# The second expert stage's norm, routing and scatters get other units in the attention's turns

## What was changed

What a turn carries is spread over three turns instead of two. The norm stays in the turn with D even, with later units: power at 6, shift at 9, normalising at 10 and 11, high half at 16, low half at 17. In the next turn (D odd) the rows are transposed at 2, copied at 4, multiplied with the router at 13, and the experts chosen at 14 to 23. In the third turn (D even, which also has the next group's norm) come `either`, the ranks and the places, at 0 to 7, and four scatters at 10, 13, 16, 18; the other four at 5, 16, 18, 20 of the turn after. The last group differs: its transposes and router product come at 20 to 22 of its norm's turn (turn 17), and choice, ranks and places together in turn 18, while all eight scatters of group 5 go in turn 17. The waits that guard the shared bank move along. The diff, its core:

```diff
@@ -1328,6 +1328,7 @@
     SCALE = HD ** -0.5
     PACK = 32
     RMS_EPS = 1e-6
+    SEND_AT = {0: (10, 13, 16, 18, 19, 20, 22, 23), 4: (5, 16, 18, 20)}
 
     with ExitStack() as ctx:
         nm = Names(nc, ctx, tag)
@@ -1477,11 +1478,15 @@
 
 
             if not routed or D is None or D < 2:
-                return None, None, None, None
+                return None, None, None, ()
             g = D // 2 - 1
             if D % 2 == 0:
-                return g, None, None, g - 1 if g else None
-            return None, g, g if g + 1 < routed else None, None
+                if g == 0:
+                    return g, None, None, ()
+                return g, None, g - 1, (g - 1, 0, 8 if g + 1 == routed else 4)
+            if g + 1 == routed:
+                return None, g, g, ()
+            return None, g, None, (g - 1, 4, 8) if g else ()
 
...
-                    if norms is not None and u == 3:
+                    if norms is not None and u == 6:
...
-                    if sends is not None and u in (17, 18, 20, 22):
-                        scatter(sends, (17, 18, 20, 22).index(u))
-                    if sends_on is not None and u in (5, 16, 18, 20):
-                        scatter(sends_on, 4 + (5, 16, 18, 20).index(u))
+                    if sends and u in SEND_AT[sends[1]] and sends[1] + SEND_AT[sends[1]].index(u) < sends[2]:
+                        scatter(sends[0], sends[1] + SEND_AT[sends[1]].index(u))
...
                     if norms is not None:
-                        if u in (6, 7):
-                            normalise(norms, (0, 1) if u == 6 else (2, 3))
-                        if u == 8:
+                        if u in (10, 11):
+                            normalise(norms, (0, 1) if u == 10 else (2, 3))
+                        if u == 16:
...
-                        if u == 14:
-                            a.wait_ge(n_xT_in_psum, norms + 1)
-                            nc.scalar.activation(ew.xT[:, norms].rearrange("p a n -> p (a n)"), m16[1], ACT.Copy).then_inc(n_xT_ready, 1)
+                    g = routes if u == 4 and places is None else norms if u == 21 and norms == routed - 1 else None
+                    if g is not None:
+                        a.wait_ge(n_xT_in_psum, g + 1)
+                        nc.scalar.activation(ew.xT[:, g].rearrange("p a n -> p (a n)"), m16[1], ACT.Copy).then_inc(n_xT_ready, 1)
...
-                if u == 5:
+                if u == 9:
                     dve.wait_ge(n_rstd_ready, g + 1)
...
-                if u == 10:
+                if u == 17:
                     dve.wait_ge(n_hi, g + 1)
...
             def route_part(g, u):
 
-                tiles = slice(g * TG, (g + 1) * TG)
-                if u == 3:
...
-                if u == 4:
...
-                if u == 5:
+                if u == 14:
+                    take_logits(g)
+                if u == 15:
+                    first_expert(g)
+                if u == 17:
...
+                if u == 21:
+                    without_first()
+                    greatest(1, rest)
+                if u == 22:
+                    equals(1, rest)
+                    counts()
+                if u == 23:
+                    firsts(1)
+
+            def place_part(g, u):
+
+                if u == 0:
+                    mark_either(g)
+                if u == 4:
+                    take_ranks(g)
+                if u == 5:
+                    place_pairs(g)
                 if u == 7:
-                    own.settle()
...
-                if u == 9:
+                    number_rows(g)
+
+            def last_part(g, u):
+
+                if u == 3:
+                    take_logits(g)
+                if u == 7:
+                    first_expert(g)
+                    counts()
+                    firsts(0)
+                if u == 8:
+                    without_first()
                     greatest(1, rest)
                     equals(1, rest)
-                if u == 10:
+                if u == 9:
                     counts()
                     firsts(1)
-                if u == 12:
...
+                if u == 10:
+                    mark_either(g)
                 if u == 14:
...
-                    last.then_inc(ranks_taken, 1)
+                    take_ranks(g)
                 if u == 15:
...
+                    place_pairs(g)
                 if u == 17:
...
+                    number_rows(g)
 
...
-                    if routes is not None:
+                    if routes is not None and places is None:
                         route_part(routes, u)
+                    if places is not None and routes is None:
+                        place_part(places, u)
+                    if places is not None and routes is not None:
+                        last_part(places, u)
...
-            def bank_free(A, C, D):
...
-                    if routes is not None and u == 2:
-                        if C is not None:
-                            pe.wait_ge(qmT_ready, C * 2 + 2)
-                        else:
-                            pe.wait_ge(o_weighted, D * 2 + 1)
-                        router_product(routes)
+                    if u == 2 and routes is not None and places is None:
+                        pe.wait_ge(qmT_ready, C * 2 + 2)
+                        transpose_x(routes)
+                    if u == 2 and places is not None and routes is None:
+                        pe.wait_ge(qmT_ready, C * 2 + 2)
+                        ranks(places)
+                    if norms is not None and norms == routed - 1:
+                        if u == 20:
+                            pe.wait_ge(o_weighted, C * 2 + 1)
+                            transpose_x(norms)
+                        if u == 22:
+                            router_product(norms)
                     if (u == 5 and D is not None) or (u == 17 and C is not None):
                         b, half = (D, 1) if u == 5 else (C, 0)
                         pe.wait_ge(oT_copied, (b * 2 + half + 1) * 2)
@@ -2128,7 +2187,11 @@
                             if C is not None:
                                 pe.wait_ge(qmT_ready, C * 2 + 2)
                             if routes is not None:
-                                pe.wait_ge(logits_taken, routes + 1)
+                                pe.wait_ge(n_xT_ready, routes + 1)
+                                if places is not None:
+                                    pe.wait_ge(logits_taken, routes + 1)
+                            elif places is not None:
+                                pe.wait_ge(ranks_taken, places + 1)
                             pe.wait_ge(o_weighted, D * 2 + 1)
                         else:
                             if D is not None:
@@ -2170,18 +2233,18 @@
                         for j in range(2):
                             last = nc.tensor.transpose(m_ps[:, 0, j * P:(j + 1) * P], on[:, j].rearrange("p h d -> p (h d)"), ident[:])
                         last.then_inc(onT_in_psum, 1)
-                    if norms is not None and u == 13:
-                        bank_free(A, C, D)
-                        transpose_x(norms)
                     if routes is not None and u == 13:
-                        bank_free(A, C, D)
-                        ranks(routes)
+                        bank_free(A, D)
+                        if places is None:
+                            router_product(routes)
+                        else:
+                            ranks(routes)
                     if u == 15 and D is not None:
                         pe.wait_ge(onT_ready, D + 1)
-                        if norms is not None:
-                            pe.wait_ge(n_xT_ready, norms + 1)
                         if routes is not None:
-                            pe.wait_ge(ranks_taken, routes + 1)
+                            pe.wait_ge(logits_taken, routes + 1)
+                            if places is not None:
+                                pe.wait_ge(ranks_taken, routes + 1)
                         if A is not None:
                             pe.wait_ge(v_taken, A * 2 + 2)
                         for j in range(2):
```

More of the change, by code:

```diff
@@ new lines, in take_ranks, with place_pairs @@
+            def take_ranks(g):
+                dve.wait_ge(ranks_in_psum, g + 1)
+                own.mark(nc.vector.tensor_tensor(base[:], c_ps[:, 0:TG], ew.run[:].unsqueeze(1).broadcast_to([P, TG, E]), ALU.add))
+                own.settle()
+                nc.vector.tensor_tensor(ew.run[:], ew.run[:], c_ps[:, TG], ALU.add).then_inc(ranks_taken, 1)
+            def place_pairs(g):
+                nc.vector.tensor_reduce(n_words[:, g % 2, :, 0], rest[:], op=ALU.add, axis=AX.X)
+                dve.wait_ge(ranks_taken, g + 1)
+                own.mark(nc.vector.tensor_tensor(placed[:], chosen[:], base[:].unsqueeze(1).broadcast_to([P, 2, TG, E]), ALU.mult))
@@ L1881, in route_part, with number_rows @@
+            def number_rows(g):
+                own.settle()
```

(5 more changed lines are left out.)

47 lines of the change are left out of this document (21 added, 26 removed).

## The computation

```python
def _L0_ffn_ref(x, router_w, experts_bias, w1, w3, w2, sw1, sw3, sw2):
    ...
    logits = xf @ router_w.T + experts_bias
    rw, sel = jax.lax.top_k(logits, K)                    # K = 2 of E = 8
    rw = jax.nn.softmax(rw.astype(jnp.float32), axis=-1)
    ...
def _L0_attn_ref(x, Wq, bq, Wk, bk, Wv, bv, Wo, bo, head_norm_w, lq1, lk1, lq2, lk2):
    ...                                                   # 16 heads, two maps each, rotary
    a1 = jax.nn.softmax(s1, axis=-1)                      # causal
    a2 = jax.nn.softmax(s2, axis=-1)
    attn = a1 - lam[None, :, None, None] * a2
    out = jnp.einsum('bhqk,bhkd->bhqd', attn, v)
    out = out * jax.lax.rsqrt(jnp.mean(out * out, axis=-1, keepdims=True) + EPS)
    ...
x = x + 0.5 * _L0_ffn_ref(_layernorm(x), ...)
x = x + _L0_attn_ref(_layernorm(x), ...)
x = x + 0.5 * _L0_ffn_ref(_layernorm(x), ...)
...
```

## Where the time went without the edit

| | us |
|---|---|
| median of 3 runs | 1402.62 (1399.84 to 1404.45) |
| the profiled execution | 1404.28, of which span 1402.6 |
| TensorE busy | 1121.4 |
| VectorE busy | 1004.1 |
| GpSimd busy | 870.2 |
| ScalarE busy | 728.4 |
| row maxima, line 1784 (384 instructions) | 261.3 busy, 111.0 idle before them |
| exponentials, line 1636 (384) | 227.4 busy, 187.8 idle before them |

### Profiler output for the unedited kernel

The page is one execution under the profiler, slowest core; times in us unless marked ns, Lnnn a source line. Parts: engine busy times, 40 slices in busy tenths (PEclk is TensorE's granted clock), DMA queues, the critical chain, the costliest instruction groups (busy, mean ns, idle before and its releaser), DMA issues. The chain is left out here.

```text
span 1402.6 us, 32749 instructions
## 1 busy us (share of the span) xinstructions
PE 1121.4 (80%) x11701; PEld 836.3 (60%) x11701; DVE 1004.1 (72%) x2586; ACT 728.4 (52%) x1311; POOL 870.2 (62%) x1041
## 2 busy tenths in 40 slices
PE   2845993689999888888889888678992796999788
PEld 1524772456666666666666665446772584777667
DVE  6864784587786878787887866377784865788773
ACT  4722553456665666656665666244551553344164
POOL 4774774246665767777776767452774333888742
PEclk9877997589999999999999999589996797999989
DMA  8114331001010111011011100042332100000001
GB/s 245 46 48 120 107 89 47 23 24 25 24 25 24 34 30 31 18 28 32 21 34 30 26 22 11 8 147 58 106 89 89 62 1 0 1 1 1 1 16 45
DMA packets 63883, 62.76 MB, mean 45 GB/s; under 512 B 10992, under 2 KB 53392, under 8 KB 63344
## 3 DMA queue, kind: packets, MB, share of 16 engines
q1 hardware_dynamic: 54288, 39.66, 10.8%
q0 software_dynamic: 9440, 21.02, 4.4%
HBM read 28.10 MB, written 24.17 MB: 37 GB/s over the span
## 5 line engine op out<-in xcount | busy, mean ns | idle before, releaser
L1784 DVE TENSOR_REDUCE diff_q_pack<-diff_s_ps 128x2 f16<-128x512 f32 (+1 forms) x384 | 261.3, 692 | 111.0 <-PE diff_s_ps L2011 109.9
L1636 ACT ACTIVATE diff_prob<-diff_st_ps 128x512 f32<-128x512 f32 x384 | 227.4, 601 | 187.8 <-PE diff_st_ps L2028 186.1
L1569 POOL TENSOR_SCALAR_AFFINE_SELECT diff_prob<-diff_prob 128x256 f32<-128x256 f32 (+1 forms) x384 | 187.2, 493 | 165.2 <-ACT diff_prob L1636 161.9
L397 POOL DMA_INDIRECT exp_ys<-moe_y_sb,moe_dest x156 | 150.4, 964 | 98.4 <-ACT moe_y_sb L507 72.2
L2011 PE MATMUL diff_s_ps<-diff_k_one,diff_qT 128*128 128x128 f16 (+1 forms) x1024 | 153.6, 254 | 0.0
L2028 PE MATMUL diff_st_ps<-diff_qmT,diff_k_one 128*128 128x256 f16 (+1 forms) x1024 | 150.6, 250 | 2.7 <-ACT diff_prob L1636 2.5
L2051 PE MATMUL diff_ot_ps<-diff_prob,diff_v 128*32 128x128 f32 x3072 | 127.8, 285 | 17.6 <-POOL diff_prob L1569 10.1
L1536 POOL TENSOR_TENSOR diff_rms<-diff_ms,all_neghalf 128x8 f32<-128x8 f32 x64 | 105.3, 1646 | 5.1 <-DVE diff_ms L1808 5.1
L2051 PEld LDWEIGHTS diff_ot_ps<-diff_prob,diff_v 128*32 128x32 f32 x3072 | 74.7, 111 | 54.4 <-issue 24.1
L2011 PEld LDWEIGHTS diff_s_ps<-diff_k_one,diff_qT 128*128 128x128 f16 x1024 | 93.3, 102 | 22.2 <-issue 4.0
L2342 POOL TENSOR_TENSOR lin_y<-lin_state,lin_qT 128x512 f32<-128x512 f32 x64 | 82.0, 1282 | 17.7 <-DVE lin_state L2485 15.9
(11 more groups left out here) (354 smaller groups left out, 3160.4 us busy)
## 6 DMA issues: line engine op xcount, KB each, us to landing
moe_xg<-exp_xs SPq DMA_DIRECT2D x78, 130.0 KB, 2.2
diff_k_one<-diff_kT SPq DMA_DIRECT2D x128, 64.0 KB, 2.0
diff_yg<-exp_ys SPq DMA_DIRECT2D x14, 256.0 KB, 2.9
ffn_yg<-exp_ys SPq DMA_DIRECT2D x6, 512.0 KB, 5.1
exp_ys<-moe_y_sb,moe_dest POOLq DMA_INDIRECT x156
all_x<-in_x SPq DMA_DIRECT2D x4, 512.0 KB, 5.9
moe_up<-in_w SPq DMA_DIRECT2D x16, 128.0 KB, 3.3
out<-all_x SPq DMA_DIRECT2D x8, 256.0 KB, 2.3
```

Source lines behind the costliest of these rows:

```text
L397: nc.gpsimd.indirect_dma_start(out=ew.ys, out_offset=bass.IndirectOffsetOnAxis(ap=dest[:, s, j:j + 1], axis=0), in_=y_sb[:, s % YR, j], in ...
L1569: nc.gpsimd.affine_select(out=pr, in_=pr, compare_op=ALU.is_ge, fill=0.0, base=0, pattern=[[0, n], [1, P]], channel_multiplier=-1).then_in ...
L1636: nc.scalar.activation(prob[:, u % RING], st_ps[:, u % 2], ACT.Exp, scale=SCALE).then_inc(exp_ready, 1)
L1784: nc.vector.tensor_reduce(q_pack[:, par, j, m0:m0 + n, 3 * HD], s_ps[:, u % 2].rearrange("p (m k) -> p m k", m=n), op=ALU.max, axis=AX.X, ...
```

## Forecast, written ahead of the run

No engine is full; TensorE, busy 80%, loses time to waits and half clock in attention turns. Gains 5.4 + 22.5 + 3.5 + 0.4 + 0 + 0.5 = 32.3 us off 1402.6 give 1370, range 1359 to 1385.

## On the chip

Change in run time: -2.3%.

The kernel after takes 1369.89 us (median of four runs, 1367.67 to 1371.85) for 1403.53 of the kernel before (median of four, 1399.84 to 1409.44): a ratio of 0.977, 95% interval 0.974 to 0.979. The forecast was 1370. The profiled execution has a span of 1370.0 us for 1402.6, so the two traces can be compared with each other and with the medians.

What follows compares the result with a forecast made beforehand.

Steps and rivals of the forecast that it cites:

- Norm turns: Attention turns with D even, carrying a norm: 40.77 us to 36.3, a gain of 4.5 (3.3 to 5.0) each.
- wait, ranks and `ranks_taken`: Norm turn, early units: `n_rstd` wait gone -0.8, rank products at unit 2 +0.2, TensorE's `ranks_taken` wait at unit 5 +0.1.
- The 0.2 for the unseen: Norm turn: an allowance of +0.2 us in the sum for costs not foreseen.
- Routing turns: Attention turns with D odd: 37.85 us to 37.2, a gain of 0.7 (-0.3 to 1.8) each.
- The -0.4 for the `logits` operation and the overlap at unit 10: Routing turn: unit 3's operation that held the `oT` copy, and the choice's overlap with the rotary sum, go: -0.4 us.
- The 0.8 for `first_expert`: Routing turn, unit 15: two VectorE operations in a back-to-back row beside GpSimd's differences cost +0.8 us (0.4 to 1.2).
- Turn 16: The routing turn without a new batch, 31.18 us: a gain of 0.4 us.
- The terms -2.0 and +2.3: Turn 17: output product's wait and slow transposes go, -2.0 us; two more scatters between GpSimd's selects, +2.3; net 0.
- A: Rival, chance 0.15: both turn kinds come down near turn 4, norm 35.9 and routing 36.3 us; 1361 us in all.
- B: Rival, chance 0.21: half given back through VectorE held beside GpSimd (1.2 and 2.2 us cases) and new waits; 1385 us.
- C: Rival, chance 0.04: something else, say the `kT` copy, ends the wait at unit 15 as late; 1400 us.
- D: Rival, chance 0.04: the `xT` copy's wait moves along, TensorE idles at unit 5 and its clock falls; 1416 us.

Runs made afterwards that it cites:

- both experiments on the wait: Kernel before, once without the `xT` transposes, copy and waits (1379.2 us), once with 20 identity transposes ahead of TensorE's wait at unit 15 (1394.7 us).
- its experiment: Kernel after with `first_expert` of the routing turns moved from unit 15 to 17: 1363.6 us, a routing turn 36.22 us for 37.28.
- the norm put back: Kernel after with the norm's steps back at units 3 to 10, transposes left in the next turn: 1385.3 us.

## Looking back

### Why the prediction came out

The time was right, 1370 for 1369.9, and the mechanism of the largest term, the norm turns, was too. That it came out to the microsecond is luck: turn 17 gained 3.7 us more than the sum had and the expert stage, which the sum left out, lost 3.4, and the norm turns' 2.1 too many met the 1.9 too few of the routing turns and turn 16. The same program gave 1367.5 to 1374.05 us.

*Norm turns: right, mechanism and size.* -4.5 forecast, -4.8 measured; with turn 5 the six gave 30.0 us for 27.9. By stretches: to maximum 8 -0.69, where wait, ranks and `ranks_taken` had been booked at -0.5; 8 to 15 -0.46 for -0.5; 15 to 17 -3.80 for -3.8, tested by both experiments on the wait; behind 17 +0.13, where the low part took 0.73 us and not 2.2, for +0.1. The 0.2 for the unseen wasn't there. Turn 5: 5.8 for 5.4. One reading in the working was wrong: the low part's 0.68 us and the scan's 0.21 are called "alone", but all the low parts and scans of those lengths ran beside a GpSimd instruction. Two of the three low parts had started just ahead of the rotary sum; the third and the scans stood beside a small root (128x8), which didn't hold them, and six of the fourteen scans took 0.47 to 0.49. The terms of the sum don't hang on the word.

*Routing turns: right, with sizes off.* -0.57 for -0.7. To maximum 8 +0.05 (+0.1 booked), 8 to 15 -1.65, 15 to 17 +0.92 (+0.8 booked for `first_expert`), behind it +0.1 (+0.2 booked). The -0.4 for the `logits` operation and the overlap at unit 10 shows at most in the second stretch, where 1.35 to 1.75 were booked; in the first it isn't there. The 0.8 for `first_expert` had the right sign and nearly the size, and its experiment paid out 1.06.

*Turn 16: wrong, -0.4 forecast, +0.84 measured.* The step that failed took the routing turn's gain over to a turn without a new batch, and didn't count the scatter that now stands at unit 5 in GpSimd's closed row: 0.41 of it, by experiment. In that turn the 1.0 us of `first_expert` isn't paid (32.00 with it at 17), but neither is there much to gain at 13. Of the other 0.43, 0.26 lie in the first profile of before (31.18 for 31.44); the last 0.2 were not tested.

*Turn 17: the sum 0 for 3.7.* The terms -2.0 and +2.3 left the clock out. At like clock the net is a gain of some 0.5 us; the rest is fewer stretches at half clock (0.90 for 0.79), and the same program gave 0.80 the next time. The +2.3 was too much: taking two scatters out gave back some 0.5, so they stood less on the path than a closed row suggested. So was the -2.0, it seems: the kernel before without transposes and copy took 31.02 us at 0.83 in this turn, 2.1 less, of which 1.4 are the clock's by the rate above. Both are estimates from single executions.

*The expert stage: not in the sum at all, 3.4 given back.* The prediction ends its sum with the attention, since the change touches that alone. The code behind is untouched, but half clock falls elsewhere in it.

*Rivals.* A asked for routing turns of 36.3: they reach 36.2 once `first_expert` leaves unit 15, and not before, as the argument against A said. B's 1.2 and 2.2 us cases didn't come in the kernel after, but the norm put back shows meetings of their kind at other instructions (1.64 for 1.03, and 1.64 for 0.75). C and D are excluded: the norm turns' stretch is 2.57 and TensorE's clock 1.00 in every turn from 5 to 16. The one TensorE wait of over 1 us that is new stands at unit 17 of the routing turns, behind `first_expert`, and not at unit 5.

### What to carry to other kernels

Where a wait of TensorE is taken away, look at the granted clock behind it and book the half clock as well; here it was 1.5 us on a wait of 2.33. Put small VectorE operations with two SBUF inputs where GpSimd isn't reading the SBUF, and look at what they push: here the neighbours paid more (0.42 us) than the operation itself (0.35), and TensorE waited for the one behind. A step moved by a microsecond re-timed later meetings of the two engines here (1.5 us on 1.0), and later stages got other clock stretches, so a forecast needs a few us of room even for code that isn't touched.

### What the runs showed of the hardware

The same program gave turn 17 in 29.42 and in 32.22 us, and whole runs of 1367.5 to 1368.0 us and of 1371.7 to 1374.1. At the start of the expert stage TensorE is idle twice, with 0.6 us of work between: for 1.35 or 1.40 and then 1.12 us in the kernel after, where half clock followed (0.69 over the 9 us around), twice, and for 1.46 or 1.62 and then 1.12 us in the kernel before, where it did not (1.00), twice. So the longer idle time was the one without half clock. Filling idle time with transposes kept the clock up where they stood, but in the expert stage the first 60 us had the same 0.82, with the half clock later. Where VectorE's low part and GpSimd's rotary sum met, the one that came second was held: with the low part 0.03 us ahead they took 0.68 and 1.78 us, and with a select of GpSimd's already running as the low part started, 2.21 and 1.27.
